# Two feed-forward blocks on one core: the second block's gate and up in two passes of eleven units, eighteen of 22 by seven products

## The chip, the cores and the metric
One core of a Trainium2 chip runs one program. The metric is the device time of a run in microseconds, as the median of the runs shown. The program uses the tensor engine (TensorE, PE), VectorE (DVE), ScalarE (ACT), GpSimd (POOL) and SyncE (SP), which issues every DMA from one queue.

## The reference
x has 4 x 512 = 2,048 rows of 512 float32 values. Each of two blocks adds to x the layer norm of a gated feed-forward of its layer norm; in the first, half of the 1,376 gate values of each row, those of smallest magnitude, are set to zero.

```
s = silu(xn @ w_gate.T)                      # xn = layernorm(x), 512 -> 1376
s = 0 where |s| is among the 688 smallest of its row
x = x + layernorm((s * (xn @ w_up.T)) @ w_down.T)
y = (silu(xn @ W_gate.T) * (xn @ W_up.T)) @ W_down.T   # xn of the new x
x = x + layernorm(y)
```

## The kernel before
Everything is float32. TensorE takes operands of a type with fewer mantissa bits, so each operand is kept as a high part (a copy by ScalarE) and a low part (value minus high part, by VectorE), and each product is three matmuls: low x high, high x low, high x high. The 2,048 rows are sixteen row tiles of 128.

**First block**, tile by tile (`product`, `down`, L713 and L727): 72 matmuls with 460 or 456 columns for gate and up, then top-k selection of tile j on ScalarE (`count`, L940), GpSimd (`newton`) and VectorE (`find_below` to `select`, `swap_h`), a move of h through DMA (`move_h`), its split (`split_h_hi`, `split_h_lo`), and two tiles later 33 matmuls with 512 columns for the down product. The new x of a tile is stored to DRAM, and row tiles of x for the second block are loaded, normalised (`x_stats`, `x_normalise`) and moved among the first block's tiles; `XSEQ` is their order and `TWO` the iterations that prepare two.

**Second block, first half** (tiles 0 to 7, in two groups of four): `chunk` (L748) makes gate or up of 128 features for 512 rows in twelve matmuls, transposed, so that h stands with the features on the partitions; `down2` (L769) multiplies it at once by W_down. The weights come from DRAM copies (`copy_raw`, `load_pairs`) over the first block's weights and are split pair by pair (`split_pair_hi`, `split_pair_lo`, L1267).

**Second block, second half** (tiles 8 to 15): a unit is 128 features of gate and up for 1,024 rows. It is a 2 x 2 block product (gate and up of a left operand, two halves of the 512 inputs; two halves of the rows), made by seven products of six matmuls instead of eight (`strassen`, L802, in the order `PSEQ7`). GpSimd makes four sums of the left operands of a unit (`left_sums`, L1818 to L1823), ScalarE and VectorE split seven of them (`left_hi`, `left_lo`, L1472); the right operands, made once, are sums of quadrants of x (`right_sum`, `right_lo`). VectorE adds the seven products to gate and up of both row halves and multiplies them (`gate0`, `sum_u2`, `sum_u4`, `gate1`, `sum_u3`, `up1`, `up0`, `h1`, `h0`, L1481 to L1537), and h goes to DRAM (`store_h`). Behind the eleventh unit `down_tile` (L816, L823) takes each row tile: h of ten features chunks is loaded from DRAM (`load_tile`), split in two parts (`tile_hi`, `tile_lo`, L1551), and the eleventh chunk, 96 features, comes straight from the last unit (`last_h_hi`, `last_h_lo`).

The order is written out by hand for each engine. TensorE's is this, at the place that the change touches:

```
            for u in range(JC):
                for i in PSEQ7:
                    strassen(u, i)
            for k in range(S_TILES):
                down_tile(k)
```

## Time and profile before

| what | before |
|---|---|
| median of 3 runs (range) | 729.16 us (729.15 to 730.11) |
| the profiled execution, its own time | 729.42 us |
| its span, first to last instruction | 727.6 us |
| mean granted TensorE clock | 0.999 of full speed |
| busy: PE, DVE, ACT, POOL | 99%, 73%, 51%, 24% of the span |
| matmuls and transposes of TensorE | 3,235 |

The profile is that of one execution. Busy is the time in which an engine works on an instruction. A matmul's own duration overlaps with the next one's, so its price is the distance from start to start. Idle time of VectorE, ScalarE or GpSimd counts only where TensorE waits for it.

### The profile page before, as it was taken

How to read it: one execution, taken by the hardware profiler on the slowest of the kernel's cores; microseconds unless marked ns; L12 is line 12 of the kernel's file. 1: busy time of each engine (PE TensorE's matmuls, PEld its weight loads, DVE VectorE, ACT ScalarE, POOL GpSimd, SP SyncE). 2: the span in 40 equal slices, each digit the busy share in tenths (PEclk: the TensorE clock that was granted, in tenths of full speed). 3: DMA queues.
4: the chain of work that ended last, by engine and by line, in shares of the span. 5: the costliest groups of instructions: out<-in, count | busy, mean ns of one | idle time of the engine just before them, and what ended most of it. 6: DMA issues, size and time to landing. Idle time of an engine off the chain costs nothing.

```text
span 727.6 us, 9630 instructions
## 1 busy us (share of the span) xinstructions
PE 717.0 (99%) x3235; PEld 604.9 (83%) x3235; DVE 528.5 (73%) x954; ACT 369.5 (51%) x592; POOL 176.1 (24%) x322
## 2 busy tenths in 40 slices
PE   8999999999999999999999999999999999999996
PEld 7888788888888888888888888788878888887885
DVE  6889688888977788897977644465466988886442
ACT  5886577767667667676736322132133433323221
POOL 0432232333322332323201000010026234410010
PEclk9999999999999999999999999999999999999999
DMA  8541435344355534655843513334403443334431
GB/s 281 197 110 57 94 108 126 93 108 115 110 136 136 123 83 123 156 137 142 281 137 97 167 36 71 59 116 73 101 30 109 150 119 109 99 120 129 148 127 43
DMA packets 109123, 86.50 MB, mean 119 GB/s; under 512 B 65520, under 2 KB 89072, under 8 KB 108880
## 3 DMA queue, kind: packets, MB, share of 16 engines
q1 hardware_dynamic: 109072, 85.88, 42.7%
q8 instruction: 25, 0.41, 0.2%
q14 instruction: 26, 0.21, 0.1%
HBM read 53.08 MB, written 22.09 MB: 103 GB/s over the span
## 4 chain that ended last, share of the span: by engine, by line
PE 80%; issue 7%; DVE 5%; ACT 4%; POOL 4%; DMA 0%; POOLq 0%; DVEq 0%
PE gu_ps L748 16%; PE y_ps L727 12%; PE gu_ps L713 11%; PE tr_ps L713 8%; PE gu_ps L802 7%; PE tr_ps L769 6%; PE tr_ps L802 5%; PE gu_ps L816 4%; PE tr_ps L816 3%; ACT junk L940 3%; PE y_ps L769 2%; POOL move L1809 2%; PE y_ps L802 2%; POOL thr L1812 1%; DVE below L1388 1%
## 5 line engine op out<-in xcount | busy, mean ns | idle before, releaser
L940 ACT ACTIVATE junk<-absv,thr 128x1383 bf16<-128x1383 f32 x96 | 139.2, 1450 | 49.0 <-POOL thr L1812 48.2
L727 PE MATMUL y_ps<-down_hi,hT 128*128 128x512 f32 x352 | 108.9, 390 | 0.0
L727 PEld LDWEIGHTS y_ps<-down_hi,hT 128*128 128x128 f32 x352 | 66.1, 188 | 14.4
L727 PE MATMUL y_ps<-down_lo,hT 128*128 128x512 f32 x176 | 69.4, 394 | 0.4 <-DVE hT L1306 0.4
L713 PE MATMUL gu_ps<-gate_hi,xT 128*128 128x460 f32 (+1 forms) x232 | 67.4, 371 | 0.0
L713 PE MATMUL gu_ps<-up_hi,xT 128*128 128x460 f32 (+1 forms) x232 | 67.2, 371 | 0.0
L1809 POOL TENSOR_SCALAR move<-sgn 128x1 f32<-128x1 f32 x80 | 40.4, 505 | 93.3 <-ACT junk L940 93.2
L1793 POOL TENSOR_TENSOR yrstd<-yvar,half 128x1 f32<-128x1 f32 x32 | 18.7, 583 | 132.7 <-DVE yvar L1315 132.4
L1786 POOL TENSOR_TENSOR xrstd<-xvar,half 128x1 f32<-128x1 f32 x32 | 18.7, 584 | 129.6 <-DVE xvar L1278 129.6
L713 PEld LDWEIGHTS gu_ps<-gate_hi,xT 128*128 128x128 f32 x232 | 43.9, 189 | 5.0
L713 PEld LDWEIGHTS gu_ps<-up_hi,xT 128*128 128x128 f32 x232 | 43.6, 188 | 5.1
L713 PE MATMUL gu_ps<-gate_lo,xT 128*128 128x460 f32 (+1 forms) x116 | 43.7, 377 | 1.7 <-DVE xT L1300 1.5
L713 PE MATMUL tr_ps<-gate_hi,xT 128*128 128x460 f32 (+1 forms) x152 | 44.1, 371 | 0.0
L713 PE MATMUL tr_ps<-up_hi,xT 128*128 128x460 f32 (+1 forms) x152 | 44.0, 371 | 0.0
L713 PE MATMUL gu_ps<-up_lo,xT 128*128 128x460 f32 (+1 forms) x116 | 43.2, 373 | 0.0
L1438 DVE TENSOR_TENSOR prod<-gu_ps,prod 128x512 f32<-128x512 f32 (+1 forms) x22 | 15.1, 685 | 36.7 <-PE gu_ps L748 36.3
L727 PEld LDWEIGHTS y_ps<-down_lo,hT 128*128 128x128 f32 x176 | 33.1, 188 | 7.9 <-issue 1.1
L1428 DVE SCALAR_TENSOR_TENSOR prod<-absv,kth,prod 128x1376 f32<-128x1376 f32 x16 | 26.5, 1656 | 15.2 <-DVE anyflag L1419 10.4
L1812 POOL TENSOR_SCALAR thr<-move,step,thr 128x1 f32<-128x1 f32 x80 | 34.7, 433 | 9.0
L1802 POOL TENSOR_SCALAR unit<-gains,asum 128x5 f32<-128x5 f32 x16 | 10.7, 668 | 104.1 <-DVE absv L1337 104.0
L993 ACT ACTIVATE prod<-gu_ps 128x512 f32<-128x512 f32 (+1 forms) x22 | 13.0, 593 | 42.6 <-PE gu_ps L748 42.6
L1388 DVE SCALAR_TENSOR_TENSOR below<-absv,thr 128x1376 f32<-128x1376 f32 x16 | 26.4, 1649 | 10.9 <-POOL thr L1812 10.9
(329 smaller groups left out, 1800.9 us busy)
## 6 DMA issues: line engine op xcount, KB each, us to landing
absv<-prod SPq DMA_DIRECT2D x64, 176.0 KB, 3.3
xin<-x_scratch SPq DMA_DIRECT2D x20, 256.0 KB, 2.9
h_scratch<-prod SPq DMA_DIRECT2D x20, 256.0 KB, 2.5
xres<-in_L_attn_x SPq DMA_DIRECT2D x16, 256.0 KB, 5.1
x_scratch<-xres SPq DMA_DIRECT2D x16, 256.0 KB, 3.2
xin<-in_L_attn_x SPq DMA_DIRECT2D x13, 256.0 KB, 3.6
xT<-xin SPq DMA_DIRECT2D x52, 64.0 KB, 2.4
xg_even<-xin SPq DMA_DIRECT2D x48, 64.0 KB, 2.4
```

Of the source, the lines that this page charges most:

```text
L713: last = nc.tensor.matmul(dst[:, 0:CW[n]], xt, w, start=(c == 0 and i == 0), stop=(c == KC - 1 and i == 2))
L727: last = nc.tensor.matmul(y_ps[:, :], h, w[:, c, :], start=(c == 0 and i == 0), stop=(c == JC - 1 and i == 2))
L748: last = nc.tensor.matmul(dst[0:k, :], w, xt[:, s, c, :], start=(c == 0 and i == 0), stop=(c == KC - 1 and i == 2))
L769: last = nc.tensor.matmul(y_bank(b)[:, :], h[0:k, toks], w[0:k, j, :], start=(j == 0 and i == 0), stop=(j == JC - 1 and i == 2))
L802: last = nc.tensor.matmul(m_bank(u, i)[0:k, :], w[:, rows], xt[:, cols], start=(c == 0 and n == 0), stop=(c == 1 and n == 2))
L816: nc.tensor.matmul(y_bank(b)[:, :], h[:, toks], w[:, j, :], start=(j == 0 and i == 0), stop=False)
L940: nc.scalar.activation(junk[:, 0:I + PAD], absv[:, q, A0 - PAD:A0 + I], ACT.Sign, bias=thr[:, q:q + 1], scale=-1.0, accum_out=sgn[:, q:q + ...
L1388: nc.vector.scalar_tensor_tensor(below[:, :], values(q), thr[:, q:q + 1], values(q), ALU.is_le, ALU.mult).then_inc(below_done, 1)
L1428: nc.vector.scalar_tensor_tensor(prod[:, q, 0:I], values(q), kth[:, 0:1], prod[:, q, 0:I], ALU.is_gt, ALU.mult).then_inc(h_done, 1)
L1786: nc.gpsimd.tensor_tensor(xrstd[:, :], xvar[:, :], half[:, :], ALU.pow).then_inc(xr_done, 1)
L1809: stepped(nc.gpsimd.tensor_scalar(move[:, :], sgn[:, q:q + 1], sgn[:, q:q + 1], float((WINDOW - 1) ** 2) + 0.5, ALU.mult, ALU.is_gt))
L1812: nc.gpsimd.tensor_scalar(thr[:, q:q + 1], move[:, :], step[:, :], thr[:, q:q + 1], ALU.mult, ALU.add).then_inc(thr_done, 1)
```

## The change
The two halves of the second block become two passes of the same form, each of eleven units for eight row tiles (1,024 rows) and eight down tiles behind them. Units 0 to 3 of the first pass are made by eight plain block products (`plain`: four results, each of twelve matmuls, straight from left and right operands; `silu_quad`, `h_quad` take them out), all other eighteen by seven. The second block's weights are read from their own tensors, a unit at a time (`load_left`), and only W_down is loaded as a whole (`load_down`, split in units 5 to 10). A unit's left operands stand in one of four places (`PLACES`: a, b, c, d). Twice as many iterations of the first block prepare two tiles of x. The down product of the last first-block tile stands behind plain unit 3. VectorE makes the right sums of pass 1, GpSimd those of pass 2 among the down tiles.

```diff
-    XSEQ = list(range(12)) + [12, 16, 13, 17, 14, 18, 15, 19] + list(range(20, 32))
+    XSEQ = list(range(8)) + [a for r in range(8) for a in (8 + r, 16 + r)] + list(range(24, 32))
     POS = {a: k for k, a in enumerate(XSEQ)}
-    TWO = range(11, 15)
+    TWO = range(7, 15)
+    LATE = 11
...
-    HALVES = 2
-    S_TILES = HALVES * GT
-    S0 = TILES - S_TILES
-    PLAIN = S0 // GT
-    PSEQ7 = [1, 2, 6, 5, 3, 7, 4]
-    M_AT = {(u, i): 7 * u + n + 1 for u in range(JC) for n, i in enumerate(PSEQ7)}
...
-    LEFT = [0, 4, 1, 2, 5, 6, 7, 3]
...
+    PASSES = 2
+    S_TILES = 2 * GT
+    UNITS = PASSES * JC
+    PSEQ = [1, 2, 3, 6, 5, 4, 7]
+    PLAIN = 4
+    QUADS = 4
+    M_AT = {(u, i): QUADS * PLAIN + 7 * (u - PLAIN) + n + 1 for u in range(PLAIN, UNITS) for n, i in enumerate(PSEQ)}
...
+    UNIT_AT = [QUADS * (u + 1) if u < PLAIN else M_AT[u, PSEQ[-1]] for u in range(UNITS)]
...
+    LEFT = [4, 1, 2, 7, 6, 5, 3]
...
-    RIGHT = {1: (0, 0), 2: (0, 1), 6: (1, 0), 5: (1, 1), 3: (0, 2), 7: (1, 2), 4: (0, 3)}
+    PLACES = "bdbdbadbadb" + "abcabcabcab"
...
+    RIGHT = {6: (0, 0), 5: (0, 1), 4: (0, 2), 1: (1, 0), 2: (1, 1), 3: (1, 2), 7: (1, 3)}
...
-            return (gu_lo if t % 2 == 0 else gu_hi)[0][:, (JC - 3) * KC * P:(JC - 3) * KC * P + (JC - 1) * P]
...
+            return (gu_lo if t % 2 == 0 else gu_hi)[1][:, 4 * SW:4 * SW + (JC - 1) * P]
...
-            if t % 3 == 0:
+            if t % 2 == 0:
                 return hT[:, 0, 0:n], hT[:, 1, 0:n]
-            return gu_hi[t % 3 - 1][:, 0:n], gu_lo[t % 3 - 1][:, 0:n]
+            flat = h_two[:, :, :].rearrange("p a b -> p (a b)")
+            return flat[:, 0:n], flat[:, n:2 * n]
...
+        PAIR_AT = {5: (0,), 6: (1,), 7: (2,), 8: (3,), 9: (4,), 10: (5,)}
+        L_AT = {u: [] for u in range(UNITS)}
+        L_AT[3].append(PLACES.index("a"))
+        for u in range(2, UNITS):
+            if u not in (PLACES.index("a"), JC + 1, JC + 2):
+                L_AT[earlier(u)].append(u)
...
+        D15 = 4
...
+        R_AT = {2: (1,), 3: (2,), 5: (3,), 6: (6, 5), 7: (4, 7)}
+        LEFT_AT = {3: JC, 4: JC + 1}
...
+                store_h(u, 0)
                 store_h(u, 1)
-                if u + 3 < JC:
-                    load_left(u + 3)
+                if u in X_MOVED_AT:
+                    move_x(X_MOVED_AT[u])
+                if u == 1:
+                    move_h(TILES - 1)
+                    store(TILES - 2)
+                    load_res(TILES - 1)
+                elif u == 3:
+                    load_down()
+                elif u == D15:
+                    store(TILES - 1)
...
+                elif u == JC - 2:
+                    load_tile(0, 1)
+                    load_tile(1, 1)
...
+            def plain(u):
                 k = width(u)
-                lhi, llo = (t[:, (LEFT.index(i) - 1) * SLOT:LEFT.index(i) * SLOT] for t in left(u))
-                rhi, rlo = right(i)
-                for c in range(2):
-                    rows, cols = slice(c * k, (c + 1) * k), slice(c * GW, (c + 1) * GW)
-                    for n, (w, xt) in enumerate(((llo, rhi), (lhi, rlo), (lhi, rhi))):
-                        last = nc.tensor.matmul(m_bank(u, i)[0:k, :], w[:, rows], xt[:, cols],
-                                                start=(c == 0 and n == 0), stop=(c == 1 and n == 2))
-                last.then_inc(m_done, 1)
+                pe.wait_ge(l_lo, u + 1)
+                for n in range(QUADS):
+                    before_it = QUADS * u + n - len(line)
+                    if before_it >= 0:
+                        quad_read(*divmod(before_it, QUADS))
+                    else:
+                        taken_out(last_in[quad_bank(u, n).name])
+                    m, half = divmod(n, 2)
+                    for a, b in (((1, (1, 0)[half]), (2, (2, 3)[half])), ((7, (1, 0)[half]), (4, (2, 3)[half])))[m]:
+                        if u == 0:
+                            pe.wait_ge(r_lo, r_at(0, b))
+                        at = LEFT.index(a) * SLOT
+                        lhi, llo = (t[:, at:at + SLOT] for t in left(u))
+                        rhi, rlo = right(0, b)
+                        for c in range(2):
+                            rows, cols = slice(c * k, (c + 1) * k), slice(c * GW, (c + 1) * GW)
...
+            plain(0)
             down(TILES - 2)
-            for j in range(2, 4):
-                chunk(0, j, 0)
-                chunk(0, j, 1)
+            for u in range(1, PLAIN):
+                plain(u)
+            for u in range(PLAIN, D15):
+                strassen(u)
             down(TILES - 1)
-            for j in range(4, 6):
-                chunk(0, j, 0)
-                chunk(0, j, 1)
-            for j in range(4):
-                down2(0, j, range(GT))
-            for g in range(PLAIN):
-                for j in range(6 if g == 0 else 0, JC):
-                    chunk(g, j, 0)
-                    chunk(g, j, 1)
-                    if g > 0 and j == 0:
-                        down2(g - 1, JC - 1, range(GT))
-                    if j >= 2 and (g, j) != (PLAIN - 1, JC - 1):
-                        down2(g, j - 2, range(GT))
-                if g < PLAIN - 1:
-                    down2(g, JC - 2, range(GT))
-            for r, chunks in ((0, 2), (1, 2), (0, 1), (1, 1), (2, 3), (3, 3)):
-                for j in range(JC - 3, JC - 1) if chunks > 1 else ():
-                    down2(PLAIN - 1, j, (r,), last_tile=(j < JC - 2 and r == GT - 1))
-                if chunks != 2:
-                    down2(PLAIN - 1, JC - 1, (r,))
-            for u in range(JC):
-                for i in PSEQ7:
-                    strassen(u, i)
-            for k in range(S_TILES):
-                down_tile(k)
+            for u in range(D15, JC):
+                strassen(u)
+            for r in range(S_TILES):
+                down_tile(r)
+            for u in range(JC, UNITS):
+                strassen(u)
+            for r in range(S_TILES, 2 * S_TILES):
+                down_tile(r)
...
             def tile_hi(t, part):
                 c0, cn = H_PARTS[part]
                 act.wait_ge(t_in[t % 2][part], 16 * (t // 2 + 1))
-                if t >= 3:
-                    act.wait_ge(y_done, TILES + S0 + t - 2)
-                elif t > 0:
-                    act.wait_ge(m_done, M_AT[JC - 1, (2, 5)[t - 1]])
+                act.wait_ge(y_done, TILES + max(t - 1, 0))
+                g, r = divmod(t, S_TILES)
+                if r == 1:
+                    act.wait_ge(lasth_lo, 2 * (g + 1))
+                    for half in range(2):
+                        for i in range(2):
+                            stores = sum(sum_place(u) == i and u % JC < JC - 1 for u in range(JC * (g + 1)))
+                            act.wait_ge(h_out_done[half][i], 16 * stores)
                 cols = slice(c0 * P, (c0 + cn) * P)
                 nc.scalar.activation(tile_h(t)[0][:, cols], tile_raw(t)[:, cols].bitcast(F32),
...
+            left_lo(0)
+            for i in (1, 2, 3, 0):
+                right_lo(0, i)
             for n in range(3):
                 times_up(last, n)
-            split_pair_lo(1)
-            split_pair_lo(NPAIR)
             y_stats(last - 2)
-            find_below(last)
             split_h_lo(last - 1)
             add_residual(last - 2)
-            split_pair_lo(NPAIR + 1)
+            left_lo(1)
+            h_quad(0, 0)
+            for i in TSEQ:
+                right_sum(i)
+            h_quad(0, 1)
+            x_stats(XE[0])
+            find_below(last)
+            x_normalise(XE[0])
             find_top(last)
+            y_stats(last - 1)
+            x_stats(XE[1])
+            left_lo(2)
+            x_normalise(XE[1])
             find_flag(last)
+            right_lo(0, 6)
             select(last)
+            right_lo(0, 5)
             swap_h(last)
-            times_up2(0)
-            split_h2_lo(0)
-            times_up2(1)
-            split_h2_lo(1)
-            y_stats(last - 1)
-            for k in (2, NPAIR + 2):
-                split_pair_lo(k)
             add_residual(last - 1)
+            h_quad(1, 0)
+            h_quad(1, 1)
+            left_lo(3)
+            right_lo(0, 4)
+            x_stats(XE[2])
+            h_quad(2, 0)
+            x_normalise(XE[2])
+            h_quad(2, 1)
             split_h_lo(last)
...
+            for u in range(PLAIN, JC):
                 gate0(u)
                 sum_u2(u)
-                if 0 < u < JC - 1:
+                if u < JC - 1:
                     left_lo(u + 1)
+                if u == D15:
+                    y_stats(last)
                 sum_u4(u)
                 gate1(u)
+                if u == D15:
+                    add_residual(last)
+                for k in PAIR_AT.get(u, ()):
+                    split_pair_lo(k)
                 if u == JC - 1:
                     tile_lo(0, 0)
-                    tile_lo(0, 1)
                 sum_u3(u)
                 up1(u)
+                up0(u)
                 h1(u)
-                if u == JC - 1:
-                    last_h_lo(1)
-                up0(u)
-                if u < JC - 1:
-                    h0(u)
-            h0(JC - 1)
-            last_h_lo(0)
+                h0(u)
+            tile_lo(0, 1)
+            last_h_lo(0, 0)
+            last_h_lo(0, 1)
             tile_lo(1, 0)
             tile_lo(1, 1)
-            for k in range(S_TILES - 1):
...
+            def right_sum(i):
+                if i == TSEQ[0]:
+                    pool.wait_ge(m_done, UNIT_AT[JC - 1])
+                    for a in (XT2 - 2, XT2 - 1):
+                        pool.wait_ge(x_moved[POS[a] % 2], 64 * (moved(a) // 2 + 1))
+                elif i != 7:
+                    pool.wait_ge(r_sum[1], TSEQ.index(i))
+                b11, b12, b21, b22 = (x_quad(k, half).bitcast(F32) for k in range(2) for half in range(2))
+                p, q = {5: (b12, b11), 6: (b22, right_sum_at(1, 5)), 4: (right_sum_at(1, 6), b21), 7: (b22, b12)}[i]
...
-            left_sums(0)
-            left_sums(1)
-            for r in range(GT):
-                y_rstd(TILES + S0 - GT + r)
-            for u in range(2, JC):
-                left_sums(u)
+                if r in (0, 2):
+                    left_sums(JC + r // 2)
+                if r in (4, 5):
+                    for i in TSEQ[2 * r - 8:2 * r - 6]:
+                        right_sum(i)
```

TensorE's instructions: `chunk`'s 528 matmuls and `down2`'s 264 go, `plain` has 192, `strassen` 756 instead of 462, `down_tile` 528 instead of 264; all others keep their number, so 3,193 stand where 3,235 stood.

**VectorE, behind the transpose of h of tile 14 (first row), at the end of the first block.** L1267 is `split_pair_lo`, L1344 and L1319 `times_up` of tile 15, L1306 and L1273 `split_h_lo`. Before:

```order
L1291 STREAM_TRANSPOSE prod<-prod 128x1408
L1267 TENSOR_TENSOR gate_lo<-gate_lo,gate_hi 128x1024
L1344 TENSOR_TENSOR prod<-gu_ps,prod 128x460 x2
L1344 TENSOR_TENSOR prod<-tr_ps,prod 128x456
L1267 TENSOR_TENSOR gate_lo<-gate_lo,gate_hi 128x1024
L1267 TENSOR_TENSOR up_lo<-up_lo,up_hi 128x1024
L1311 BN_STATS ystat<-y_ps 128x6
L1313 BN_AGGR ymv<-ystat 128x2
L1315 TENSOR_SCALAR yvar<-ymv 128x1
L1388 SCALAR_TENSOR_TENSOR below<-absv,thr 128x1376
```

Now (L1419 `left_lo`, L1413 `right_lo`, L1278 to L1282 `y_stats`):

```order
L1258 STREAM_TRANSPOSE prod<-prod 128x1408
L1419 TENSOR_TENSOR gate_lo<-gate_lo_raw,gate_hi 128x1024
L1413 TENSOR_TENSOR up_lo<-xg_even,up_hi 128x1024 x3
L1413 TENSOR_TENSOR xT<-xg_even,xT 128x1024
L1319 TENSOR_TENSOR prod<-gu_ps,prod 128x460 x2
L1319 TENSOR_TENSOR prod<-tr_ps,prod 128x456
L1278 BN_STATS ystat<-y_ps 128x6
L1280 BN_AGGR ymv<-ystat 128x2
L1282 TENSOR_SCALAR yvar<-ymv 128x1
L1273 TENSOR_TENSOR hT<-absv,hT 128x512 x2
L1273 TENSOR_TENSOR hT<-absv,hT 128x384
L1305 TENSOR_TENSOR xres<-y_ps,xres 128x512
```

The left operand of unit 0 and four right operands stand ahead of `times_up` of tile 15, where one pair of weights stood.

**VectorE, last unit and first down tiles.** Before (L1481 `gate0`, L1488 `sum_u2`, L1496 `sum_u4`, L1503 `gate1`, L1551 `tile_lo`, L1543 `last_h_lo`):

```order
L1481 TENSOR_TENSOR up_hi_raw<-y_ps,prod 96x512
L1488 TENSOR_TENSOR prod<-gu_ps,prod 96x512
L1496 TENSOR_TENSOR prod<-gu_ps,prod 96x512
L1503 TENSOR_TENSOR prod<-gu_ps,prod 96x512
L1551 TENSOR_TENSOR hT<-gate_lo,hT 128x1024
L1551 TENSOR_TENSOR hT<-gate_lo,hT 128x256
L1509 TENSOR_TENSOR prod<-gu_ps,prod 96x512
L1517 TENSOR_TENSOR prod<-gu_ps,prod 96x512
L1531 TENSOR_TENSOR prod<-prod 96x512
L1543 TENSOR_TENSOR xT<-prod,xT 96x512
L1525 TENSOR_TENSOR prod<-prod,tr_ps 96x512
L1537 TENSOR_TENSOR prod<-prod,up_hi_raw 96x512
```

Now, in pass 1 (L1456, L1463, L1471, L1478 the same four, L1289 `split_pair_lo` of W_down, L1526 `tile_lo`, L1484 to L1512 `sum_u3`, `up1`, `up0`, `h1`, `h0`):

```order
L1456 TENSOR_TENSOR gate_hi_raw<-tr_ps,prod 96x512
L1463 TENSOR_TENSOR prod<-gu_ps,prod 96x512
L1471 TENSOR_TENSOR gate_lo_raw<-tr_ps,prod 96x512
L1478 TENSOR_TENSOR gate_lo_raw<-gu_ps,gate_lo_raw 96x512
L1289 TENSOR_TENSOR down_lo<-down_lo_raw,down_hi 96x512
L1526 TENSOR_TENSOR hT<-up_lo,hT 128x1024
L1484 TENSOR_TENSOR prod<-gu_ps,prod 96x512
L1492 TENSOR_TENSOR prod<-tr_ps,prod 96x512
L1500 TENSOR_TENSOR prod<-prod,tr_ps 96x512
L1506 TENSOR_TENSOR prod<-prod,gate_lo_raw 96x512
L1512 TENSOR_TENSOR prod<-prod,gate_hi_raw 96x512
L1526 TENSOR_TENSOR hT<-up_lo,hT 128x256
```

A piece of W_down has come ahead of the first `tile_lo`; the last h's low part (`last_h_lo`) has moved behind all sums and behind the rest of the tile. On ScalarE the high part of down tile 1 (`tile_hi`, L1068 before) waited for a product of the last unit; it now waits for the low parts of the last h and for the stores of h.

**GpSimd, down tiles 4 and 5 between the passes** (L1761, L1763 `y_rstd`, L1793 `right_sum`):

```order
L1761 TENSOR_TENSOR yrstd<-yvar,half 128x1
L1763 TENSOR_SCALAR ybias<-ymv,yrstd 128x1
L1793 TENSOR_TENSOR gate_lo_raw<-xg_even 128x1024
L1793 TENSOR_TENSOR gate_lo_raw<-xg_even,gate_lo_raw 128x1024
L1761 TENSOR_TENSOR yrstd<-yvar,half 128x1
L1763 TENSOR_SCALAR ybias<-ymv,yrstd 128x1
L1793 TENSOR_TENSOR gate_lo_raw<-gate_lo_raw,xg_even 128x1024
L1793 TENSOR_TENSOR up_lo_raw<-xg_even 128x1024
```

Four sums of 1,024 columns now stand ahead of the norms of tiles 5 and 6, where VectorE had made them during a plain chunk.

## Rows read from the trace of the kernel before

**Rows 1.** The page: busy us (share of the span) and instructions of each engine
```profile
PE 717.0 (99%) x3235; PEld 604.9 (83%) x3235; DVE 528.5 (73%) x954; ACT 369.5 (51%) x592; POOL 176.1 (24%) x322
```

**Rows 2.** PE's waits: who for whom, us in total, times, longest
```profile
PE y_ps L830 <- DVE prod L1241: 1.7, 1, 1.7
...
PE y_ps L727 <- DVE hT L1306: 0.4, 2, 0.2
```

**Rows 3.** Chain of waits in order of time: start us, us, what
```profile
360.31 10.88 PE gu_ps L748 x48
371.19 7.55 PE y_ps L727 x33
...
567.17 5.44 PE gu_ps L802 x24
...
654.28 5.56 PE gu_ps L802 x24
661.23 7.00 PE tr_ps L816 x30
```

**Rows 4.** Timeline of PE, three places: start us, us, line, op, count
```profile
360.15 0.39 PE L748 MATMUL gu_ps<-xg_even,gate_lo 128*128 128x512 f32 x1
...
661.07 0.40 PE L816 MATMUL tr_ps<-down_lo,hT 128*128 128x512 f32 x1
...
721.04 0.63 PE L823 MATMUL tr_ps<-down_hi,xT 96*128 96x512 f32 x2
```

**Rows 5.** Busy time in three stretches: us, PE, PEld, DVE, ACT, POOL, PEclk, DMA
```profile
234.00:257.00 23.00, 23.00 (x109) 20.06 (x108) 17.95 (x38) 14.50 (x25) 6.76 (x14) 1.00 0.45 114
257.00:280.00 23.00, 23.00 (x109) 20.05 (x108) 20.16 (x43) 15.90 (x29) 7.07 (x16) 1.00 0.50 119
...
592.00:640.00 48.00, 48.00 (x214) 39.75 (x212) 40.18 (x52) 16.77 (x20) 20.74 (x22) 1.00 0.37 107
```

**Rows 6.** Timeline of VectorE inside a unit of products
```profile
608.62 2.02 DVE L1472 TENSOR_TENSOR xg_even<-stage,xg_even 128x1792 fp32r<-128x1792 f32 x1
610.55 0.69 DVE L1496 TENSOR_TENSOR prod<-tr_ps,prod 128x512 f32<-128x512 f32 x1
611.34 0.69 DVE L1503 TENSOR_TENSOR prod<-y_ps,prod 128x512 f32<-128x512 f32 x1
```

**Rows 7.** Timeline of VectorE, end of the first block
```profile
358.48 1.18 DVE L1267 TENSOR_TENSOR gate_lo<-gate_lo,gate_hi 128x1024 fp32r<-128x1024 f32 x1
359.58 1.17 DVE L1344 TENSOR_TENSOR prod<-gu_ps,prod 128x460 f32<-128x460 f32 x2
...
371.32 1.59 DVE L1393 MAX8 top<-below 128x8 f32<-128x1376 f32 x1
...
379.16 0.65 DVE L1438 TENSOR_TENSOR prod<-gu_ps,prod 128x512 f32<-128x512 f32 x1
```

**Rows 8.** Timeline of GpSimd in the units of products
```profile
574.05 0.74 POOL L1818 TENSOR_TENSOR stage<-stage 128x256 f32<-128x256 f32 x1 [9.13 <-DMA stage<-raw]
...
599.88 1.83 POOL L1818 TENSOR_TENSOR stage<-stage 128x256 f32<-128x256 f32 x1 [5.47 <-DMA stage<-raw]
```

**Rows 9.** Timeline of SyncE's queue, time to issue
```profile
358.58 2.80 SPq L454 DMA_DIRECT2D absv<-prod  x4
...
547.95 0.79 SPq L532 DMA_DIRECT2D absv<-raw  x2
```

**Rows 10.** DMA issues: count, KB each, median us from issue to landing
```profile
down_lo<-raw SPq DMA_DIRECT2D x5, 512.0 KB, 5.6
stage<-raw SPq DMA_DIRECT2D x8, 256.0 KB, 3.4
```

**Rows 11.** Timeline of VectorE at the first down tiles
```profile
667.18 1.56 DVE L1551 TENSOR_TENSOR gate_lo<-gate_hi 128x1024 fp32r<-128x1024 f32 x2 [0.26 <-ACT gate_hi L1068]
```

**Rows 12.** GpSimd's groups by form: count, busy, mean ns, idle before
```profile
L1818 POOL TENSOR_TENSOR absv<-absv 128x192 f32<-128x192 f32 x1 | 1.9, 1912 | 5.3 <-DMA absv<-raw 5.3
L1821 POOL TENSOR_TENSOR absv<-absv 128x192 f32<-128x192 f32 x1 | 0.6, 603 | 0.0
```

967 lines of the change are left out of this document (446 added, 521 removed).

## Prediction
> **What bounds the kernel now.** I read the page first. TensorE (PE) is busy 717.0 of 727.6 us, VectorE 528.5, ScalarE 369.5, GpSimd 176.1 [rows 1]. So the time is TensorE's work plus whatever TensorE waits for. Its waits come next: the list has four entries, from 1.7 us down to 0.4, all of them at the start of the program but the last, which is two waits of 0.2 [rows 2]. From the first weights on, TensorE runs without a gap. The chain of waits in order of time then gives the price of one matmul with 512 columns: 24 in 5.44 us and 48 in 10.88, so 0.2267 us each, for gate and up and for the products alike [rows 3]. Where the units are 96 wide it is 5.56 / 24 = 0.2317; in a down product 7.55 / 33 = 0.2288, and in the first down tile behind the last unit 7.00 / 30 = 0.2333 [rows 3]. The second block starts at 360.15, the down tiles of its second half at 661.07, and the last matmul ends at 721.67 [rows 4]. The 5.9 us behind that are the last tile's norm and store, which the change leaves alone.
>
> **What is removed.** Gate and up of the second block take, before, 2 x 11 x 24 plain matmuls (528) for the first eight tiles and 11 units of 42 (462) for the last eight: 990. After, it is four units of 48 (192) and eighteen of 42 (756): 948. So seven units lose six matmuls each, 42 in all. Nothing else changes in number: 1,152 in the first block, 528 in its down product, 528 in the second down product, and 37 transposes, so 3,235 becomes 3,193. At 0.2267 us that is **-9.52 us**, all of it on the path, since TensorE is the path. The weights' way through an internal copy (twelve DRAM copies and the loads of gate and up from it) falls away too; nothing waits for it now, so it counts as nothing.
>
> **What is added: waits of TensorE.** The work that TensorE is relieved of makes VectorE denser, and the second block now has two borders between units and down tiles where there was one. I go through the places where something could be late.
>
> *First block, tiles 7 to 14.* Two row tiles of x are prepared in each of eight iterations instead of four. An iteration with one takes 17.95 us of VectorE in 23.0, one with two 20.16 [rows 5], while TensorE is busy for all 23.0 in both. So the four new ones cost 2.2 us of cover, not of path. Price: 0. Without cover it would be 4 x 2.2 = 8.8, but 2.8 us per iteration are left.
>
> *Plain unit 0.* TensorE comes to it at 360.15 [rows 4]. VectorE ends the transpose of h of tile 14 at 358.48 and then has, by the new order, the split of the left operand and four right ones, 1,024 columns each, one every 1.10 us [rows 7]. The fifth (quadrant 0) would be there at 358.5 + 5.5 = 364.0; TensorE asks for it behind 12 matmuls, at 362.9. That is 1.15 us late. VectorE comes there earlier, though: 0.6 us of a split of x is gone ahead of it, and iteration 14 has lost a row tile of 2.2. Bounds 0 and 1.15; I take **+0.4**, nearer to zero since both shifts are certain and only how much of them reaches the transpose is not.
>
> *Left operands of units 2 to 5.* The narrow one is unit 4, the first with seven products. ScalarE now splits h of tile 14 between two counts of tile 15, and so waits there until that h, whose move takes from 358.58 to 361.4 to issue [rows 9], has landed. Behind it stand a count, the norm and the residual of tile 13, for which down product 14 waits: I estimate the residual at 370.7, 0.7 us ahead of TensorE (371.4), and VectorE held until about 371.0. From there to the half-products of unit 1 it has 27.2 us: eight pieces of 1,024 columns at 1.13 (9.0), the top-k end of tile 15 (1.6 for the comparison, 7.8 from maximum to transpose [rows 7]), two tiles of x at 2.2 (4.4), four half-products, norm statistics and a residual (4.2). So they stand at 398.2. Now SyncE's queue: four issues of x moved and four of h at 2.80 us for four [rows 9], a store and a load (0.8), three issues of the left operand at 0.4 [rows 9]: 406. It lands 3.4 us later [rows 10], four GpSimd sums take 0.74 each [rows 8], 1.7 of ScalarE and 1.93 of VectorE [rows 6] follow: 416.1. TensorE wants it at 360.15 + 0.4 + 4 x 10.88 + 2 x 7.55 = 419.2. So 3.1 us to spare. The other end: landing in 5.6 us as the large loads do [rows 10] and every sum at 1.83 [rows 8] makes 422.7, 3.5 us late. I take 0, as the left loads of the same size show 3.4.
>
> *Units 5 to 10.* VectorE's work per unit is 7 dependent steps of 0.61 to 0.79 and two free ones, and 1.93 for the left split [rows 6]; 8.0 us of 9.52 busy now (40.18 of 48.0) [rows 5]. A piece of the down weights (1.13) is added in each of six units: some 9.35 of 9.52. That just fits; the left split ends 8.2 us into the unit, 1.3 before it is used. Price: 0.
>
> *The two borders.* The order of products puts 5 at the fifth place and VectorE's sum of it, gate 1, and (first pass only) the last piece of down_lo ahead of the first down tile's split. Counted in the last unit, of 9.73 us: 5 x 1.39 + 0.17 = 7.12 for the product, then 0.79 + 0.61 + 0.61 + 1.13 = 10.26 in pass 1, 9.7 without the piece in pass 2. So TensorE waits **0.55** and 0. Down tile 1 now waits on ScalarE for both last halves' lo part, because its place h_two lies over the buffers of the sums; before it waited for a product only. From the last product: three dependent sums, two products for h, the tile's end, four steps of last_h over two engines, 1.0 for hi and 1.13 for lo: 8.2 to 8.5 us behind it. The tile before takes 7.7 (33 x 0.2333). Before, the same split came at 667.18 + 1.1 = 668.3 [rows 11] for a tile starting at 668.8. I take **0.3** and **0.5**. Together +1.35; bounds 0 (as now) and 3.
>
> *Between the passes.* All tiles of x for pass 2 are moved by the fourth down tile; the right operands 1, 2, 3 are split by tile 5, sums 5, 6, 4, 7 are GpSimd's. Price 0 if a 1,024-column sum takes four times the free 0.74, 3.0 us; see below.
>
> The sum, against the profiled execution's own 729.42: -9.52 + 0.4 + 1.35 = -7.8, so 721.6. The median of the runs is 0.26 below that execution: **721.4 us**.
>
> **The rivals.** (1) *No wait anywhere* (chance 0.10). For it: TensorE has nearly none now [rows 2]. Time 729.16 - 9.52 = 719.6. (2) *The left operand's chain becomes the wait* in the first plain and seven-product units. For it: every left operand of the first four units has two places instead of three and stands in SyncE's queue behind eight issues that weren't there. Price 3.5 us as worked out: 724.9. Chance 0.20. (3) *GpSimd's sums of right operands are late.* They are not in the change's name, but the order has them. GpSimd's 256-column sum takes 0.74 us alone and 1.83 where it starts beside VectorE's split of two SBUF operands [rows 8]. At 1.83 a sum of four times the columns is 7.3 us. The first starts when down tile 4's statistics are in, about 526.8; right operand 7 is there 529.9 + four sums, and wanted at 555.6 behind six products: at 3.0 us nothing waits, at 7.3 TensorE waits 3.5 us: 724.9. Chance 0.07. The Trainium skill ("SBUF — State Buffer", Who interferes with whom) says that a VectorE instruction with two SBUF inputs and a GpSimd one that reads SBUF exclude each other for the whole instruction. By that rule the trace agrees for GpSimd, whose start waited 1.09 us; VectorE's side it doesn't show (2.02 beside and apart). By the rule VectorE too would be held for up to 3 us by each right sum, 12 us in four tiles of 30 where it has some 18 us of work, which just fits, so the sum would be the same 721.4. (4) *Slower than before, by the same sums.* If GpSimd's cost goes by the column at the rate of its worst row, 1.91 us for 192 columns [rows 12], a right sum takes 10.2 us, four end at 570.7, and TensorE waits 15.1: 736.5. It decides from 8.4 us per sum on. Against it: that row is a wait for VectorE and not a rate, the next sum of the same size takes 0.60 [rows 12]. Chance 0.03.
>
> **How the numbers follow.** Forecast 0.60, with waits of 0.5 to 3.2 us in all (720.1 to 722.8); rival 1 0.10, rival 2 0.20, rival 3 0.07, rival 4 0.03. The likeliest is the forecast: 721.4. The range takes in rival 1 at its end and rivals 2 and 3: 719.5 to 725.0. A measurement of this kernel tells 0.2% (1.5 us) from no change. All cases but the last are faster by more: 0.96; within 0.2% would need waits of 8 to 11 us, 0.01; slower 0.03.
>
> **What would show it.** TensorE's matmuls at 3,193 and 0.2267 apart; its waits of up to about 1 us on VectorE at plain unit 0, at both first down tiles and both second ones; none inside units 1 to 10 and 12 to 21; the last matmul about 7.8 us earlier, at 713.9. Rival 2 would show a wait of unit 4 on a split of the left operand, rival 3 one of unit 11 on right operand 4 or 7. The forecast is wrong if the waits in the second block exceed 3.5 us, or if the granted clock, 1.00 now [rows 5], falls in one of them.

## The result, and the profile after

| what | after | before |
|---|---|---|
| median of 5 runs each, same chip | 726.28 us (726.12 to 726.68) | 729.3 us (729.15 to 730.11) |
| ratio, 95% interval | 0.9957 (0.9943 to 0.9971) | |
| profiled execution: span | 724.6 us | 727.6 us |
| granted TensorE clock | 0.998 | 0.999 |

So the change gives 3.0 us, where 7.8 were forecast, and the time lies 1.3 us above the upper end of the range. First the busy times of the page of the changed kernel, to be set beside [rows 1].

```profile
PE 709.5 (98%) x3193; PEld 594.3 (82%) x3193; DVE 573.1 (79%) x998; ACT 380.1 (52%) x594; POOL 220.1 (30%) x354
```

TensorE has the 42 matmuls less, and is busy 7.5 us less. VectorE is busy 44.6 us more and GpSimd 44.0. More than half of what was gained is lost as waiting. The waits of TensorE from 355 us to the end (engine, line, who ended it; us in total, times, longest), where [rows 2] has none over 0.2:

```profile
PE gu_ps L826 <- DVE h_two L1526: 1.3, 2, 1.1
PE gu_ps L804 <- DVE xres L1305: 0.9, 1, 0.9
PE y_ps L826 <- issue: 0.6, 1, 0.6
PE gu_ps L804 <- DVE xg_odd L1419: 0.5, 1, 0.5
PE gu_ps L804 <- DVE gate_lo L1419: 0.4, 1, 0.4
```

The line put down to `issue` is down tile 0's wait: VectorE's split of its h ends at 488.70, and the tile starts at 488.79. This list has only what is plainly idle. Each matmul behind a wait also starts late against the pitch of 0.2267 us, so I take distances from start to start. TensorE comes to the first product at 419.14, to the first down tile at 488.79, to unit 11 at 551.05, to the second pass's down tiles at 657.37, and starts the last three matmuls at 717.80 (before: 720.80). I call the four distances S1 (units 4 to 10), S2 (eight down tiles), S3 (units 11 to 21) and S4 (up to the last three matmuls). They carry all that follows, since every experiment has them too:

| kernel | median us | before, same chip | ratio (95%) | S1 | S2 | S3 | S4 |
|---|---|---|---|---|---|---|---|
| the change | 726.28 | 729.3 | 0.9957 (0.9943 to 0.9971) | 69.65 | 62.26 | 106.32 | 60.43 |
| e1 left split first | 725.26 | 729.62 | 0.9941 (0.9928 to 0.9955) | 68.45 | 62.22 | 106.32 | 60.42 |
| e2 no low part of down | 724.74 | 729.62 | 0.9934 (0.9921 to 0.9948) | 67.66 | 62.50 | 106.30 | 60.42 |
| e3 GpSimd silent | 724.90 | 729.62 | 0.9935 (0.9922 to 0.9949) | 67.92 | 62.23 | 106.29 | 60.50 |
| e13 both left out | 724.49 | 729.66 | 0.9932 (0.9919 to 0.9946) | 67.31 | 62.69 | 106.32 | 60.50 |
| e6 tile 15 late | 728.51 | 729.62 | 0.9987 (0.9978 to 0.9996) | 69.36 | 65.72 | 105.20 | 60.50 |
| e4 tile 7 own bank | 725.25 | 729.53 | 0.9937 (0.9923 to 0.9950) | 69.17 | 62.25 | 105.79 | 60.50 |
| e5 right sums on VectorE | 725.48 | 729.53 | 0.9947 (0.9934 to 0.9961) | 68.93 | 61.60 | 105.91 | 60.50 |
| e8 left split in the gap | 724.41 | 729.53 | 0.9931 (0.9918 to 0.9945) | 69.44 | 60.93 | 105.95 | 60.42 |
| e9 four edits | 722.80 | 729.53 | 0.9908 (0.9893 to 0.9923) | 68.63 | 60.93 | 105.12 | 60.43 |
| e10 and the borders | 720.94 | 729.42 | 0.9881 (0.9864 to 0.9897) | 67.19 | 60.94 | 105.12 | 59.95 |
| e11 sums timed | 721.53 | 729.42 | 0.9893 (0.9876 to 0.9909) | 67.86 | 60.93 | 105.12 | 59.90 |
| e12 right sums back | 721.36 | 729.66 | 0.9887 (0.9872 to 0.9902) | 67.18 | 60.96 | 105.18 | 59.95 |

The shortest S1 to S4 seen are 67.2, 60.9, 105.1 and 59.9. Against these the changed kernel waits 2.45 us in S1, 1.35 in S2, 1.2 in S3 and 0.5 in S4: 5.5 us, of which the prediction had 1.35. Kernels with the same code in units 4 to 10 (the change, e4, e5, e8) have S1 from 68.93 to 69.65 in their profiled executions, so a difference in S1 under 0.7 us says nothing by itself.

**S1: VectorE falls behind.** This is VectorE's timeline in the changed kernel (start us, us, engine, line), from gate 0 of unit 6 (L1456) to gate 0 of unit 7, where the short rows are sums of products, L1419 is the split of the left operand and L1289 the piece of the down weights:

```profile
444.75 0.69 DVE L1456 TENSOR_TENSOR gate_hi_raw<-tr_ps,prod 128x512 f32<-128x512 f32 x1
445.55 0.69 DVE L1463 TENSOR_TENSOR prod<-gu_ps,prod 128x512 f32<-128x512 f32 x1
446.16 2.27 DVE L1419 TENSOR_TENSOR gate_lo<-gate_lo_raw,gate_hi 128x1792 fp32r<-128x1792 f32 x1
...
449.74 1.22 DVE L1289 TENSOR_TENSOR down_lo<-down_lo_raw,down_hi 128x1024 fp32r<-128x1024 f32 x1
450.87 0.69 DVE L1484 TENSOR_TENSOR prod<-gu_ps,prod 128x512 f32<-128x512 f32 x1
...
452.99 1.10 DVE L1506 TENSOR_TENSOR prod<-prod,gate_lo_raw 128x512 f32<-128x512 f32 x1
454.02 1.23 DVE L1512 TENSOR_TENSOR prod<-prod,gate_hi_raw 128x512 f32<-128x512 f32 x1
455.37 0.69 DVE L1456 TENSOR_TENSOR gate_hi_raw<-tr_ps,prod 128x512 f32<-128x512 f32 x1
```

No row has an idle time in brackets, here or in any unit from 5 to 9: VectorE never waits there. Gate 0 of units 5 to 9 starts at 434.80, 444.75, 455.37, 465.18 and 474.58, so its units take 9.95, 10.62, 9.81 and 9.40 us, and TensorE makes one in 9.52. The 9.40 is a unit in which GpSimd does nothing. In the three others some of the instructions whose two inputs both lie in SBUF (L1419, L1289, L1506, L1512) are longer, each beside a sum of GpSimd's. I call it a hold when an instruction of one engine stands still while one of the other engine runs. It goes both ways: unit 5's L1419 (436.20) takes its short 2.02 us, and GpSimd's sum that starts 0.26 us after it takes 2.36 in place of 0.74. GpSimd's side of the rows above:

```profile
452.11 0.74 POOL L1801 TENSOR_TENSOR up_lo_raw<-up_lo_raw 128x256 f32<-128x256 f32 x1 [2.27 <-DMA up_lo_raw<-in_L_ffn_W_up]
452.80 0.74 POOL L1802 TENSOR_TENSOR up_lo_raw<-up_lo_raw 128x256 f32<-128x256 f32 x1
453.50 1.19 POOL L1804 TENSOR_TENSOR up_lo_raw<-up_lo_raw 128x256 f32<-128x256 f32 x1
454.77 1.07 POOL L1806 TENSOR_TENSOR up_lo_raw<-up_lo_raw 128x256 f32<-128x256 f32 x1
```

VectorE's product of h takes 0.68 us alone and 1.10 and 1.23 here, GpSimd's sum 0.74 alone and 1.19 and 1.07.

**S2 and S3: two waits between the passes.** TensorE's rows at down tile 7 and at the seventh product of unit 11:

```profile
543.39 0.47 PE L826 MATMUL gu_ps<-down_lo,h_two 128*128 128x512 f32 x1 [1.09 <-DVE h_two L1526]
560.29 0.47 PE L804 MATMUL gu_ps<-up_hi,xg_odd 128*128 128x512 f32 x1 [0.92 <-DVE xres L1305]
```

The first waits for the split of tile 7's h, the second for a bank: the residual of down tile 7 (L1305) reads the bank that the seventh product writes. VectorE's and GpSimd's rows ahead of them (L1278 begins a tile's statistics, L1413 splits right operands, L1793 is GpSimd's sum of right operands, L1761 its rstd):

```profile
536.33 0.69 DVE L1305 TENSOR_TENSOR xres<-gu_ps,xres 128x512 f32<-128x512 f32 x1 [1.89 <-ACT gu_ps L967]
537.88 2.02 DVE L1419 TENSOR_TENSOR gate_lo<-gate_lo_raw,gate_hi 128x1792 fp32r<-128x1792 f32 x1 [0.86 <-ACT gate_hi L1003]
539.82 3.76 DVE L1526 TENSOR_TENSOR h_two<-up_hi,h_two 128x1024 fp32r<-128x1024 f32 x2
543.50 0.68 DVE L1278 BATCH_NORM_STATS2 ystat<-tr_ps 128x6 f32<-128x512 f32 x1
...
549.02 4.42 DVE L1413 TENSOR_TENSOR gate_lo<-gate_lo_raw,gate_hi 128x1024 fp32r<-128x1024 f32 x2
...
559.46 0.69 DVE L1305 TENSOR_TENSOR xres<-gu_ps,xres 128x512 f32<-128x512 f32 x1 [1.02 <-ACT gu_ps L967]
```

```profile
535.40 2.42 POOL L1793 TENSOR_TENSOR gate_lo_raw<-xg_even 128x1024 f32<-128x1024 f32 x1
537.90 4.26 POOL L1793 TENSOR_TENSOR gate_lo_raw<-xg_even,gate_lo_raw 128x1024 f32<-128x1024 f32 x1
...
548.83 2.40 POOL L1793 TENSOR_TENSOR up_lo_raw<-xg_even 128x1024 f32<-128x1024 f32 x1
551.19 1.53 POOL L1761 TENSOR_TENSOR yrstd<-yvar,half 128x1 f32<-128x1 f32 x1
```

So here two things come together. VectorE idles 1.89 us ahead of the residual and 0.86 ahead of the left split. And the pair L1526, 1.56 us elsewhere, takes 3.76: GpSimd's second sum, ready at 537.90, waits out VectorE's L1419 (2.02 us), then has its turn (some 2.3 us), and VectorE's pair stands still meanwhile. Which of the two costs TensorE time can't be told from these rows.

### The profile page after: what moved, and what is told of

It reads as the page before. It is cut to its first block, busy times and chain, and to the rows that moved or that the text cites. A ratio compares the mean times of both kernels' runs of the same rounds, so it can differ in the third digit from the quotient of the medians.

```text
span 724.6 us, 9783 instructions
## 1 busy us (share of the span) xinstructions
PE 709.5 (98%) x3193; PEld 594.3 (82%) x3193; DVE 573.1 (79%) x998; ACT 380.1 (52%) x594; POOL 220.1 (30%) x354
## 4 chain that ended last, share of the span: by engine, by line
PE 67%; DVE 11%; issue 9%; POOL 7%; ACT 5%; DMA 0%; DVEq 0%; POOLq 0%; ACTq 0%
PE y_ps L745 13%; PE gu_ps L731 11%; PE gu_ps L804 11%; PE tr_ps L731 8%; PE tr_ps L804 8%; PE gu_ps L826 5%; PE tr_ps L826 4%; PE gu_ps L779 3%; PE tr_ps L779 3%; ACT junk L928 2%; POOL move L1777 2%; POOL yrstd L1761 1%; POOL thr L1780 1%; DVE below L1363 1%; DVE hT L1273 1%
## 5 line engine op out<-in xcount | busy, mean ns | idle before, releaser
L1777 POOL TENSOR_SCALAR move<-sgn 128x1 f32<-128x1 f32 x80 | 42.5, 532 | 107.5 <-ACT junk L928 107.5
L731 PE MATMUL gu_ps<-gate_hi,xT 128*128 128x460 f32 (+1 forms) x232 | 67.2, 371 | 0.0
L731 PE MATMUL gu_ps<-up_hi,xT 128*128 128x460 f32 (+1 forms) x232 | 67.2, 371 | 0.0
L1761 POOL TENSOR_TENSOR yrstd<-yvar,half 128x1 f32<-128x1 f32 x32 | 22.3, 698 | 115.8 <-DVE yvar L1282 115.7
L1754 POOL TENSOR_TENSOR xrstd<-xvar,half 128x1 f32<-128x1 f32 x32 | 22.9, 717 | 95.3 <-DVE xvar L1245 95.2
L1770 POOL TENSOR_SCALAR unit<-gains,asum 128x5 f32<-128x5 f32 x16 | 9.0, 564 | 99.7 <-DVE absv L1312 99.6
L1029 ACT ACTIVATE gate_hi_raw<-gate_hi_raw 128x512 f32<-128x512 f32 (+1 forms) x18 | 11.4, 632 | 52.3 <-DVE gate_hi_raw L1456 52.3
L826 PE MATMUL gu_ps<-down_hi,h_two 128*128 128x512 f32 x120 | 37.2, 391 | 0.0
L1273 DVE TENSOR_TENSOR hT<-absv,hT 128x512 fp32r<-128x512 f32 (+1 forms) x48 | 28.1, 639 | 9.8 <-ACT hT L961 9.8
```

Source lines behind the costliest of these rows:

```text
L731: last = nc.tensor.matmul(dst[:, 0:CW[n]], xt, w, start=(c == 0 and i == 0), stop=(c == KC - 1 and i == 2))
L826: nc.tensor.matmul(y_bank(b)[:, :], h[:, toks], w[:, j, :], start=(j == 0 and i == 0), stop=False)
L1273: nc.vector.tensor_tensor(lo, raw, hi.bitcast(F32), ALU.subtract).then_inc(hlo_done, 1)
L1754: nc.gpsimd.tensor_tensor(xrstd[:, :], xvar[:, :], half[:, :], ALU.pow).then_inc(xr_done, 1)
L1761: nc.gpsimd.tensor_tensor(yrstd[:, q:q + 1], yvar[:, q:q + 1], half[:, :], ALU.pow).then_inc(yr_done, 1)
L1777: stepped(nc.gpsimd.tensor_scalar(move[:, :], sgn[:, q:q + 1], sgn[:, q:q + 1], float((WINDOW - 1) ** 2) + 0.5, ALU.mult, ALU.is_gt))
```

## The experiments

Theory A is that in S1 VectorE's work, its holds by GpSimd included, exceeds TensorE's 9.52 us a unit, so that all waits up to the first down tile are one debt. The other letters are rivals and further theories, each told where it is expected.

**e1: only the place of the left split.**

```diff
             for u in range(PLAIN, JC):
+                if PLAIN < u < JC - 1:
+                    left_lo(u + 1)
                 gate0(u)
                 sum_u2(u)
-                if u < JC - 1:
+                if u == PLAIN:
                     left_lo(u + 1)
```

> Only VectorE's order changes: in units 5 to 9 of pass 1 the split of the next left operand stands ahead of gate 0 and not behind the sum of product 6. Theory A (VectorE is behind as a whole from 428 to 489 us, so that its waits in units 7 to 9, 1.9 us with their small followers, are one debt with the wait of the first down tile): the waits of units 7 to 9 go, the one of down tile 0 (0.74) grows to about 2.1, and the time falls by at most 0.6 us, to 725.7 to 726.3. Rival B (VectorE has the room, only the place of the split is wrong): the waits go without another one, 724.4.

Measured: 725.26. The waits of units 7 to 9 are gone, the one of down tile 0 is 1.28 in place of 0.74, and S1 is 1.2 us shorter. Between the two: part of the wait was moved to the border, as theory A says, but not all of it, and the time fell by 1.0 (1.2 by the ratios), more than its 0.6. Where the split stands does count.

**e2 and e3: VectorE's load and GpSimd's holds, one at a time; e13: both.** In e2 ScalarE writes `down_lo` as a copy of `down_hi` and VectorE's pieces are left out; in e3 ScalarE copies `a21`, `a11`, `a12` in place of GpSimd's four sums.

```diff
+                act.wait_ge(phi_done, k + 1)
+                nc.scalar.activation(down_lo[0:size, j:j + n, :], down_hi[0:size, j:j + n, :].bitcast(F32),
+                                     ACT.Copy).then_inc(plo_done, 1)
...
-                for k in PAIR_AT.get(u, ()):
-                    split_pair_lo(k)
```

```diff
+                if PLAIN < u < JC:
+                    a22, a11, a12, a21, s2, s1, s4 = (left_raw(u, s) for s in range(NSLOTS))
+                    nc.scalar.activation(s1, a21, ACT.Copy).then_inc(l_sum, 1)
+                    nc.scalar.activation(s2, a11, ACT.Copy).then_inc(l_sum, 1)
+                    nc.scalar.activation(s4, a12, ACT.Copy).then_inc(l_sum, 2)
```

> Leaves out the subtraction for the low part of the second block's down weights: ScalarE writes a copy of the high part in its place, so VectorE has six pieces (1.2 to 1.8 us each in the trace, 7.3 us in all) less in units 5 to 10 and ScalarE six copies more. Theory A (VectorE's work per unit is the bound): all waits in units 7 to 9 and that of down tile 0 go (2.7 us), 723.6. Rival C (the pieces fit, what delays VectorE is only that GpSimd's sums hold it): the waits fall by half at most, 725.0 or more.

> Leaves out the sums of left operands of units 5 to 10: ScalarE makes three copies in their place and GpSimd does nothing there. VectorE keeps all of its work. In the trace VectorE's instructions with two SBUF operands are longer there by 0.64, 0.25, 0.41, 0.54 and 0.40 us (2.2 us in all) where one of GpSimd's runs beside them. Theory A with the exclusion of the two engines as part of the sum: VectorE's instructions with two SBUF operands all take their short time, and TensorE's waits from 438 to 490 fall by 1.9 to 2.3 us, to about 724.2. Rival D (the longer instructions are chance, VectorE's own work is too much): same time, 726.0 to 726.4.

> Both parts left out at once from the changed kernel: ScalarE writes a copy for the low part of the second block's down weights, and copies in place of the sums of left operands of units 5 to 10. From the first to the last product of units 4 to 10 TensorE needs 66.9 us; the changed kernel took 69.65, 67.66 without the first part of the work, 67.92 without the second. Theory A (VectorE's work with its holds against 9.52 us a unit, one debt): without both VectorE has a us and more to spare in each unit and the stretch is 66.9 to 67.2, about 724.1. Rival B (the rest of the wait comes from the place of the left split, behind two sums): it stays at 67.6 or more, 724.6.

Measured: 724.74, 724.90, 724.49. e2 takes 2.0 us off S1, e3 1.7, both together 2.3, after which S1 is 67.31 with 0.15 left at the border. The times of e2 and e3 lie 1.1 and 0.7 us above theory A's; e2's is 0.3 under the least that rival C allows, and e3's 1.1 under the least of rival D. The two don't add, since either alone brings VectorE under 9.52 us a unit or near it. In e3 VectorE's own work is the same, so what is gained is the holds: 1.7 us against the changed kernel's S1, 1.4 against the mean of the four traces with the same code (69.30). e3 shows one thing more. VectorE still enters unit 5 late, by 3.1 us (gate 0 starts at 434.88, and product 2 ends by 431.8). Each of its units then takes 9.40, and TensorE waits nowhere in units 5 to 10; only the 0.74 at down tile 0 stays. So the lateness alone costs nothing there, and the holds on top of it do. e13's stretch is 0.1 above what theory A named and well under rival B's 67.6; its time is 0.4 above theory A's and 0.1 under rival B's: the waits at tile 7 (1.45) and tile 1 (0.45) grew, so what is gained ahead of them is lost again in part.

**e6: tile 15's statistics and residual out of unit 4.** The norm on ScalarE, the rstd on GpSimd, SyncE's store of that tile and one of its loads move with them. This also needs another bank for down tile 0, so e4 makes that part alone.

```diff
-            return ([y_ps] + S_RING)[(b - TILES) % S_TILES]
+            return (S_RING + [y_ps])[(b - TILES) % S_TILES]
...
-                        pe.wait_ge(res_done, TILES + n + 2)
+                        pe.wait_ge(res_done, TILES + n + 1)
```

```diff
-                if u == D15:
-                    y_stats(last)
...
+                if r == 0:
+                    y_stats(last)
+                    add_residual(last)
                 y_stats(TILES + r)
```

> Statistics, norm and residual of the first block's tile 15 (2.1 us of VectorE and 0.45 of its idling, in unit 4) move to the first down tile of pass 1; its bank is given to the last down tile instead of the first, so every bank of a product is free a tile earlier. Theory A: VectorE reaches unit 5 about 2.5 us earlier, so the waits of units 7 to 9 and of down tile 0 (2.7 us) all but go, and unit 11's 1.07 for the bank goes too: 722.6 to 723.2. Rival E: the 2.1 us of work are late at the border instead, TensorE waits 1 to 2 us at down tiles 2 or 3, and only unit 11's wait is gained: 724 to 725.3.

> Only the banks of the second block's down tiles change: tile 0 to 6 take the bank of product 1 to 7 of the order and tile 7 takes y_ps, which no product uses, where before tile 0 had y_ps and tile 7 the bank of the seventh product. Theory F (unit 11's wait of 1.07 us is for that bank, which the residual of down tile 7 frees at 560.15): the wait goes, the 106.3 us of units 11 to 21 become 105.2, the rest stays, 725.2. Rival G (the bank only hides a right operand that is late behind GpSimd's sums): the wait stays, on the split of right operand 7, 726.0 or more.

Measured: e6 728.51, slower than any other and 2.2 us above the changed kernel. S1 is hardly shorter (69.36), against theory A's 2.5 us. Its trace says why: freed of that work, VectorE stands idle for 1.20 us in unit 5, for product 6, and then makes the same long units; time given to it ahead of the holds isn't kept. Rival E is right in kind, not in place or size (it named 725.3 at most): TensorE waits 2.21 and 2.47 us at down tiles 6 and 7, as VectorE is late in every tile from the first on. S3 is 105.20 there, so the wait in unit 11 went with the bank. In e4 alone that wait is gone too (theory F), but 0.7 us of small ones in units 17 and 19 stand in its place, at the third product: its bank is read by gate 1 only at 610.11 + 0.69, late after a left split of 2.56 us, which takes 2.02 where GpSimd is silent. The time is 725.25; 0.5 of its gain is S1's scatter.

**e5 and e8: the hold or the idling?** In e5 the four sums are VectorE's and no longer GpSimd's; in e8 the left split stands ahead of the residual, and on ScalarE ahead of the norm.

```diff
                 y_stats(TILES + r)
+                for i in {4: (5, 6), 5: (4, 7)}.get(r, ()):
+                    right_sum(i, 1)
```

```diff
-                add_residual(TILES + r)
                 if r in LEFT_AT:
                     left_lo(LEFT_AT[r])
+                add_residual(TILES + r)
```

> The four sums of right operands for pass 2 are VectorE's in place of GpSimd's, between statistics and residual of down tiles 4 and 5. Theory H (GpSimd's sum of 1,024 columns holds VectorE's instruction of two SBUF operands for its 2.4 us: 3.76 for a pair of 1.56 ahead of tile 7, 4.42 for a pair of 2.35, and delays the rstd of tile 6 by 2.1): every sum costs VectorE 1.2 us, half of it where it idles, those pairs are short again, and TensorE's waits at tile 7 (1.27) and unit 11 (1.07) fall to under 0.5 together, 724.2 to 724.6. Rival I (VectorE has four instructions more in tiles that are already longer than TensorE's 7.6 us, so the wait at tile 7 only grows): tile 7 waits over 1.3, 726.3 to 727.5.

> The splits of the left operands of units 11 and 12 move from behind the residual of down tiles 3 and 4 to ahead of it, on ScalarE ahead of the norm. Theory J (what makes VectorE late for tile 7 is its idling in the chain statistics, rstd on GpSimd, norm on ScalarE, residual: 1.7 to 1.9 us a tile, and 0.9 more ahead of each left split): the split fills the idle time, VectorE is 2 us or more earlier at tile 7, TensorE's 1.27 there goes and unit 11's 1.07 stays, 725.0. Rival H (GpSimd's sum holds the pair ahead of tile 7 for 2.3 us wherever it stands): over 0.8 of the 1.27 stays, 725.9 or more.

Measured: e5 725.48, e8 724.41. Theory H, under which e5 was to reach 724.6 or less, holds in part; theory J, which named 725.0 for e8, is the better. In e5 the first half of the pair ahead of tile 7 is short again, as its row shows:

```profile
541.08 1.22 DVE L1529 TENSOR_TENSOR h_two<-up_hi,h_two 128x1024 fp32r<-128x1024 f32 x1
```

yet TensorE still waits 0.61 us at tile 7 and 0.63 in unit 11, because VectorE comes there late all the same. In e8 the hold is still there (the same pair takes 4.22 us), and the wait at tile 7 is gone altogether (S2 60.93), the one in unit 11 down to 0.69. So the wait at tile 7 needs both: the idling in the chain of statistics, rstd, norm and residual, and the hold. With the idling filled it is gone, with the hold removed half of it stays.

**e9 and e10: together, and the borders.** e9 is e1, e4, e5 and e8 at once. e10 adds this: `tile_hi` and `tile_lo` of tile 0 stand ahead of gate 0 of the last unit, and tile 1's h gets a place that the last unit's sums don't use.

```diff
+            if (t, part) == (1, 0):
+                return gu_hi[1][:, B_AT:B_AT + 8 * P], gu_lo[1][:, B_AT:B_AT + 8 * P]
             if t % 2 == 0:
-                return hT[:, 0, 0:n], hT[:, 1, 0:n]
+                return hT[:, 0, cols], hT[:, 1, cols]
+            if t == S_TILES + 1:
+                flat = xg_odd[:, :]
...
+                if u == JC - 1:
+                    tile_lo(0, 0)
                 gate0(u)
```

> Four edits together: the left split first in units 5 to 9 of pass 1 (measured alone at 1.0 us), tile 7 in y_ps, the right sums on VectorE, the left splits in the gap. If the waits at tile 7 and unit 11 have one cause each and these edits take both away, and nothing new comes up: 726.3 less 1.1, 1.1 and 1.2, about 722.9 (722.5 to 723.4). If VectorE's four sums push the last residuals out, tile 7 or a right operand of unit 11 waits up to 1.5 us, 724.4.

> The four edits of the last kernel (722.80) and a fifth: at both borders the split of tile 0's h stands ahead of gate 0 of the last unit, on both engines, and tile 1's h has a place that no sum of the last unit uses (its first eight chunks in pass 1, all of it in pass 2), so it no longer waits for them. Theory K (the wait at tile 0 is the queue ahead of its split, the one at tile 1 the place): the waits of 1.43, 0.19, 0.18 and 0.39 us fall to under 0.4 in all, and the last h's split, which tile 0's last chunk needs at 493.4, is there at 493.2: 720.8 to 721.3. Rival L (VectorE's work up to the border is what binds, the last half of h is then late for the last chunk of tile 0 in place of the first): 0.8 to 1.2 us of the 1.6 come back at tile 0's end, 721.9 to 722.4.

Measured: 722.80 and 720.94. In e9 S2 and S3 are at their shortest, and the largest wait left is 1.43 us at the first down tile. In e10 that goes as well, and S4 loses 0.5. Rival L is seen only in small: tile 0's ninth chunk, the first of its second part, waits 0.27. The list of e10's TensorE waits has only lines of the first block:

```profile
PE y_ps L850 <- DVE prod L1230: 1.7, 1, 1.7
PE gu_ps L741 <- DVE xT L1277: 1.5, 1, 1.5
PE tr_ps L723 <- DVE xin L1260: 0.6, 1, 0.6
PE y_ps L755 <- DVE hT L1283: 0.6, 2, 0.3
```

This kernel is faster than both: 0.9881 of the kernel before, 8.5 us, where the changed kernel has 3.0.

**e11 and e12: do the holds still count?** e11 lets GpSimd's left sums of units 6 to 10 start only behind VectorE's left split; e12 gives the right sums of pass 2 back to GpSimd.

```diff
                 n = 4 * (u - PLAIN)
+                if PLAIN + 1 < u < JC:
+                    pool.wait_ge(l_lo, u)
```

> As the kernel beside it, and GpSimd's sums for unit u+2 in units 6 to 8 of pass 1 wait until VectorE's split of unit u's left operand is done, so that they run beside VectorE's sums from PSUM. Theory A with the exclusion (longer instructions of VectorE there, some 1.6 us of them, are debt that comes out at the border): VectorE's instructions with two SBUF operands take their short time more often and the last sum of unit 10 is 0.5 to 1.5 us earlier; whatever wait is left at the border falls by as much. Rival M (the sums come at other moments but meet as many long instructions; or the wait only delays the next left operand): same time within 0.3 us, or a new wait on a left operand.

> The kernel of five edits (720.94) with the sums of right operands for pass 2 back on GpSimd, 2.4 us each, where VectorE's four took 1.2 each. Theory N (the hold of VectorE's two-operand instructions by GpSimd only cost time where VectorE was late already, because of its idling ahead of the residuals): the holds of some 2 us are there in the trace, but TensorE waits for none of them, same time within 0.3 us. Rival H (a hold ahead of tile 7's split or of the last residuals is 2.3 us wherever it falls): TensorE waits over 0.5 us at tile 7 or in unit 11, 721.5 to 722.5.

Measured: 721.53 and 721.36. In e11 the longest left split of units 5 to 9 is 2.02 us, where e10 has one of 2.56, the pieces of the down weights take 1.22 to 1.29 and every product of h 0.69. So the holds are gone. The intervals of e10 and e11 overlap, but the median is 0.6 us longer, and the fastest run of e11 (721.22) is no faster than the slowest of e10 (721.20) on the same chip. Its S1 is 0.7 us longer, and its trace has a wait that e10 doesn't have, at the fifth product of unit 5:

```profile
434.64 0.50 PE L814 MATMUL tr_ps<-gate_hi,xg_odd 128*128 128x512 f32 x1 [0.33 <-DVE prod L1505]
432.57 0.69 DVE L1315 TENSOR_TENSOR xres<-y_ps,xres 128x512 f32<-128x512 f32 x1 [2.39 <-ACT y_ps L975]
430.76 0.56 POOL L1778 TENSOR_TENSOR yrstd<-yvar,half 128x1 f32<-128x1 f32 x1
```

GpSimd's delayed sums for unit 6 now stand right ahead of tile 15's rstd, which comes 2.1 us later than in e10 (430.76 against 428.71). VectorE idles 2.39 us for that tile's residual in place of 0.44, and TensorE waits 0.6 us by the distances. Without this wait S1 would be 67.25, as in e10. So theory A's gain isn't there, and the equal time of rival M isn't either: without the holds TensorE gained nothing, and the order that removed them cost 0.6.

e12 ran on another chip; by its ratio it is 0.4 us from e10, within the intervals, and its S1 to S4 are those of e10 within 0.1. The hold ahead of tile 7 is as long as in e8:

```profile
531.25 2.02 DVE L1429 TENSOR_TENSOR gate_lo<-gate_lo_raw,gate_hi 128x1792 fp32r<-128x1792 f32 x1
534.92 0.69 DVE L1315 TENSOR_TENSOR xres<-tr_ps,xres 128x512 f32<-128x512 f32 x1 [1.66 <-ACT tr_ps L975]
535.83 4.21 DVE L1536 TENSOR_TENSOR h_two<-up_hi,h_two 128x1024 fp32r<-128x1024 f32 x2 [0.21 <-ACT h_two L1059]
539.96 0.68 DVE L1288 BATCH_NORM_STATS2 ystat<-tr_ps 128x6 f32<-128x512 f32 x1
```

and S2 is 60.96, with no wait at tile 7 or in unit 11: theory N. A hold of 2.6 us costs nothing where VectorE comes to it in time.

## Why the prediction was wrong

- **The work removed: right.** 3,193 matmuls, and e10, whose TensorE waits for little in the second block, stands 8.5 us under the kernel before, which is the -9.52 with some 1.0 of short waits and late starts. The same 1.0 is in the changed kernel: -9.52, 5.5 and 1.0 make its -3.0.
- **Tiles 7 to 14, plain unit 0, left operands of units 2 to 5.** Priced 0, +0.4 and 0. TensorE waits for none of them: plain unit 0 starts at 360.04 and down product 14 at 371.03, as before. Unit 4's left split ends at 417.3 for 419.14, so 1.9 us to spare where I had 3.1; rival 2 didn't happen.
- **Units 5 to 10: the first failed step, +1.7 in place of 0** (S1 less the 0.74 at the border). The sum of VectorE's work, 9.35 of 9.52 us, was right (9.40 where nothing holds it); it comes from the steps one by one, as the 8.0 us of busy time beside it and 1.13 make 9.1. What failed is that it left out the holds: GpSimd's sums of left operands hold VectorE for 0.4 to 1.2 us a unit, and e3 prices them at 1.4 to 1.7 us in all. Two more things let them through. VectorE was taken to be on time at the start of the stretch, and it is 3.4 us late there (gate 0 of unit 5 starts at 434.80, and its product 2 ends by 419.14 + 9.52 + 2.72 = 431.4). And with 0.12 us of slack in a unit nothing late is ever made up, which should have made the term a range and not a zero. By e3 neither costs anything without the holds. GpSimd's side of a hold was in the prediction [rows 8]. VectorE's side, of which it says that the trace doesn't show it, does stand in the trace of the kernel before, once: the left split takes 2.23 us in the first unit, where a sum of GpSimd's runs ahead of it, and 2.02 in the next eight. VectorE's row and GpSimd's:

```profile
561.27 2.23 DVE L1472 TENSOR_TENSOR xg_odd<-absv,xg_odd 128x1792 fp32r<-128x1792 f32 x1
560.88 0.74 POOL L1819 TENSOR_TENSOR up_lo_raw<-up_lo_raw 128x256 f32<-128x256 f32 x1
```

- **The borders: right in sum.** Forecast 0.55 and 0 for tile 0, 0.3 and 0.5 for tile 1; measured 0.74, 0.18, 0.18, 0.39: 1.5 in place of 1.35. The 9.7 us named for pass 2 doesn't follow from its terms (10.26 less 1.13 is 9.1), but either is under 9.73. They are two causes, a queue and a place, and e10 removes all of it but 0.18, at the price of 0.27 at tile 0's ninth chunk.
- **Between the passes: the second failed step, +2.3 in place of 0.** I asked only whether right operands would be late. They are not: a sum takes 2.4 us (3.0 was taken), and rival 3 and the slower rival 4 fall. Late are two things that I didn't follow: tile 7's split (1.27), and the bank that down tile 7 shares with the seventh product of unit 11 (1.07). The Trainium skill ("SBUF — State Buffer", Who interferes with whom) has a VectorE instruction with two SBUF inputs contend with a GpSimd one that reads SBUF. The prediction stated that rule, put up to 3 us of hold on each right sum, and concluded that 12 us "just fits" beside some 18 us of VectorE's work in 30. The trace agrees with the rule on both sides, 3.76 us in place of 1.56 for VectorE's pair and 4.26 in place of 2.42 for GpSimd's sum; the conclusion was wrong, as VectorE's free time in those tiles is idling inside a chain, which nothing fills unless the order puts work there. e8 and e12 show this for tile 7: with the gap filled, the same hold costs nothing there.

The four terms of waiting measured here, 0, 1.7, 1.5 and 2.3, are the 5.5 us. The forecast's own test of failure, waits over 3.5 us in the second block, is met. The granted clock had no part in it: it is 1.00 in every stretch of the changed kernel from 419 us to the last matmuls at 718.

Open stays how much of e10's gain each of its edits brings next to the others; alone, e1, e4, e5 and e8 gave 1.2, 1.5, 0.7 and 1.9 us by their ratios, with up to 0.7 of scatter in S1 in each.

## What to carry to other kernels

Add up a helper engine's work per step, then ask for its slack in that step and how late it enters the stretch; at 98% of the step the term is a range and not a zero. Free time between a chain's links is no cover: put the work that must be done into the gap by order, which here took 1.3 us off S2 where taking the hold away took 0.7. Before moving a helper's work, look at what stands behind it in its queue: in e11 that was the rstd of a chain. Where two phases meet, follow each bank and buffer of the last step of one to its first writer in the next, not only the operands.

## What the runs showed of the hardware

- VectorE's instructions with two inputs in SBUF and GpSimd's hold each other, in these traces for about the length of the other's instruction. GpSimd's rstd of one column takes 0.55 us and 1.46 where VectorE's 1.22 us split starts with it; its sum of 1,024 columns takes 2.42 us and 4.26 behind a VectorE split of 2.02. VectorE's pair of 1.56 takes 3.76 and 4.21.
- GpSimd's sum of 1,024 columns takes 2.42 us where 256 take 0.74, so less than four times as much.
- VectorE's instructions with one input in PSUM stay at 0.69 us beside GpSimd's sums; in e11, where the sums of units 6 to 9 fall beside those, neither engine's rows are long.
